# A list of expert tiles made in three parts between iterations, and three of eight zero-row stores moved to another engine

## The edit

VectorE makes the list in three iterations: the tails and `count_rest` in iteration 2, `find_experts` in iteration 3 and `find_rows` in iteration 4, each at the end of the iteration's own work. Three of the eight stores of zero rows are issued from ScalarE's queue, after its relu of iteration 3; SyncE keeps five, after its load of iteration 6.

```diff
+OTHERS = 3
...
                 if i == NI1 + SECOND[1][0] - 1:
-                    for e in range(E):
+                    for e in range(OTHERS, E):
                         store_tail(1, e)
...
                 if i == 2:
                     nc.vector.tensor_copy(t["tails"][:], filled[:]).then_inc(seated, 1)
                     count_rest(nc, t, link)
+                if i == 3:
                     find_experts(nc, t, link, SECOND[1], 2 * NI1, E, True, True)
+                if i == 4:
                     find_rows(nc, dve, t, link, SECOND[1], 2 * NI1, E, True, True, 5)
...
+            def store_other_tail(e):
+                act.wait_ge(seated, len(LATER) + 1)
+                row = nc.scalar.value_load(t["tails"][0:1, e:e + 1], min_val=0, max_val=E * REGION - RT)
+                nc.scalar.dma_start(queue[1][bass.ds(row, RT), :], t["nothing"][:, 0:W1]).then_inc(t["tails_stored"], 16)
...
                 if i < NI1 + 3:
                     slot(SLOTS - 3 + i - NI1)
+                if i == NI1 + 3:
+                    for e in range(OTHERS):
+                        store_other_tail(e)
```

## What the kernel has to compute

```python
logits = x_flat @ w_gate + b_gate
probs = softmax(logits)
route_p, route_idx = max(probs), argmax(probs)
h = relu(einsum('nd,edm->enm', x_flat, W1) + b1)      # 128 -> 512
y = einsum('enm,emd->end', h, W2) + b2                # 512 -> 128
out = y[route_idx, arange(n)] * route_p               # and x + out
```

## Where the time went without the edit

| what | us |
|---|---|
| median of three runs (lowest, highest) | 640.02 (639.88, 647.71) |
| profiled execution, its span | 639.63, 637.9 |
| TensorE busy in the span, VectorE, ScalarE, GpSimd | 531.2, 462.6, 350.4, 340.5 |
| longest gap of TensorE among the second experts, at 563.5 | 4.71 |
| SyncE's wait for the landing of the zero rows | 3.3 |
| granted clock of TensorE 560-565, 565-570, 570-575, 575-580 | 1.00, 0.69, 0.63, 1.00 |

### One profiled run, no edit

The page is one execution under the profiler, slowest core; times in us unless marked ns, Lnnn a source line. Parts: engine busy times, 40 slices in busy tenths (PEclk is TensorE's granted clock), DMA queues, the critical chain, the costliest instruction groups (busy, mean ns, idle before and its releaser), DMA issues.

```text
span 637.9 us, 15190 instructions
## 1 busy us (share of the span) xinstructions
PE 531.2 (83%) x4931; PEld 439.4 (69%) x4931; DVE 462.6 (73%) x1320; ACT 350.4 (55%) x894; POOL 340.5 (53%) x459
## 2 busy tenths in 40 slices
PE   3189998999999999886398989999995563879995
PEld 2146666676667666664297989999894452769995
DVE  5476777977998799765477586555789887686662
ACT  2014556655565546554164766666865665736762
POOL 2104444444457744674663777777863744455655
PEclk9999999999999999996699999999998778879999
DMA  6563444445444444408231322322783112444320
GB/s 166 112 147 78 102 103 104 101 100 104 100 105 125 125 101 101 100 27 305 69 93 48 94 84 81 97 80 82 208 320 84 67 51 84 132 140 138 101 77 18
DMA packets 59531, 69.44 MB, mean 109 GB/s; under 512 B 9241, under 2 KB 50657, under 8 KB 57148
## 3 DMA queue, kind: packets, MB, share of 16 engines
q1 hardware_dynamic: 51744, 53.01, 32.8%
q0 software_dynamic: 7168, 14.77, 6.9%
q10 hardware_dynamic: 540, 0.69, 0.6%
HBM read 45.31 MB, written 23.67 MB: 108 GB/s over the span
## 4 chain that ended last, share of the span: by engine, by line
DVE 16%; PE 14%; issue 8%; POOL 7%; DVEq 3%; ACT 2%; DMA 1%; SPq 0%; POOLq 0%; ACTq 0%
POOL expert_rows L1278 6%; PE y_ps_e L1862 6%; PE h_ps_e L1850 6%; DVEq L1409 3%; DVE wb_e L1413 3%; DVE x L1486 1%; POOL expert_queues L1130 1%; DVE stats L1490 1%; DVE yt_e L1419 1%; PE xT_ps_e L1838 1%; DVE xn_e L1515 1%; ACT hT_e L1696 1%; DVE mean L1500 1%; PE h_ps_e L1919 1%; ACT L1711 1%
## 5 line engine op out<-in xcount | busy, mean ns | idle before, releaser
L616 DVE TENSOR_REDUCE mx<-max_ps 128x2 f32<-128x512 f32 (+1 forms) x192 | 128.3, 687 | 50.7 <-PE max_ps L277 48.7
L1696 ACT ACTIVATE hT_e<-h_ps_e,wb_e 128x128 f32<-128x128 f32 x448 | 122.0, 387 | 29.2 <-PE h_ps_e L1850 27.8
L457 ACT ACTIVATE pT<-sc_ps 128x1536 f32<-128x1536 f32 x64 | 92.8, 1451 | 77.4 <-PE sc_ps L305 77.0
L1413 DVE COPY wb_e<-wpack 128x1156 f32 x112 | 84.0, 791 | 50.9 <-issue 36.8
L1850 PE MATMUL h_ps_e<-xT_e,wb_e 128*128 128x128 f32 x896 | 115.3, 284 | 2.0 <-ACT hT_e L1696 1.1
L1862 PE MATMUL y_ps_e<-wb_e,hT_e 128*128 128x128 f32 x896 | 111.4, 278 | 6.5 <-DVE yt_e L1426 4.7
L1850 PEld LDWEIGHTS h_ps_e<-xT_e,wb_e 128*128 128x128 f32 x896 | 109.7, 200 | 3.6 <-ACT xT_e L1687 1.7
L1862 PEld LDWEIGHTS y_ps_e<-wb_e,hT_e 128*128 128x128 f32 x896 | 106.5, 195 | 7.1 <-DVE yt_e L1426 4.9
L1278 POOL DMA_INDIRECT expert_rows<-yt_e,go_e x72 | 79.3, 1101 | 33.2 <-issue 18.8
L862 POOL TENSOR_TENSOR turn<-eps 128x1 f32<-128x1 f32 x64 | 12.5, 196 | 143.9 <-ACT pT L457 143.8
L58 POOL DMA_INDIRECT expert_queues<-rxr,rseats x64 | 65.7, 1027 | 26.8 <-issue 17.1
(11 more groups left out here) (283 smaller groups left out, 924.4 us busy)
## 6 DMA issues: line engine op xcount, KB each, us to landing
wpack<-in_wpack SPq DMA_DIRECT2D x2, 4112.0 KB, 15.1
parts_scratch<-parts SPq DMA_DIRECT2D x16, 384.0 KB, 3.0
xt_e<-expert_queues SPq DMA_DIRECT2D x40, 129.0 KB
xt_e<-expert_queues SPq DMA_DIRECT2D x72, 64.5 KB
wpack<-parts_scratch SPq DMA_DIRECT2D x24, 192.0 KB
kst<-parts_scratch SPq DMA_DIRECT2D x24, 192.0 KB
qst<-parts_scratch SPq DMA_DIRECT2D x72, 64.0 KB
wpack<-parts_scratch SPq DMA_DIRECT2D x63, 64.0 KB
```

Of the source, the lines that this page charges most:

```text
L457: nc.scalar.activation(pT[u][:], sc_ps[:].rearrange("p a s -> p (a s)"), ACT.Exp, scale=float(DH) ** -0.5).then_inc(probs_ready, 1)
L616: nc.vector.reduce_max(mx[:, s, h0:h0 + n], max_ps[:, (k + 1) % 2, :].rearrange("p (h k) -> p h k", h=n), axis=AX.X).then_inc(unit_reduced, 1)
L1413: nc.vector.tensor_copy(wb[i % 4][:, s, :], wpack[:, bass.ds(es[s], 1), :].rearrange("p a f -> p (a f)")).then_inc(w_ready, 1)
L1696: last = nc.scalar.activation(hT[i % 2][:, s, c, :], h_ps[h_bank(i)][:, s, c * RT:(c + 1) * RT], ACT.Relu, bias=wb[i % 4][:, s, FF + c:FF ...
```

## On the chip

New time over old: 1.0066, so slower.

The changed kernel takes 644.6 us (median of 20 runs) against 640.9 us of the kernel before on the same chips: ratio 1.0066, 95% interval 1.0048 to 1.0083, which is 3.1 to 5.3 us slower. Ratios and intervals are taken from the fast runs alone (a run over 1.5% above the fastest of its kernel counts as slow), so they need not equal the quotient of the medians beside them. The profiled execution took 645.35 us with a span of 643.6, against 639.63 and 637.9 before. Some 1.2 us of that pair's difference lies ahead of everything the change touches (the transpose of iteration 0 starts at 543.67 instead of 542.41), so the two traces are compared from a common event: the scan that ends `count_rest`, at 560.81 before and at 562.03 after.

A forecast was written before the change was run, and what follows sets the result against it. The prediction took TensorE to be bound by VectorE where the change acts. It summed 1.4 us (later load) + 2.7 us (low clock) = 4.1 us slower, predicting 643.9 us, range 639.4 to 645.8.

The forecast's parts named there:

- The old gap goes: TensorE's 4.71 us wait at `second` of iteration 3 vanishes, as finishing iteration 1's result can start at 561.0.
- The load comes later: Load of iteration 7 waits for the list's end; its transpose comes at about 577.9 instead of 576.50, 1.4 us later.
- the forecast's rows: VectorE's list end at 567.04, with two iterations of 3.44 us put ahead of `find_rows`' end: about 573.9.
- TensorE cannot pass the transpose: At iteration 7's transpose, `hidden` of iteration 6 stands behind it in order; TensorE drains at about 570, waits some 7 us.
- The low clock moves with the gap: On TensorE, the low clock moves behind the new gap and costs its 2.7 us again, now after the gate.
- The stores on ScalarE gain nothing: Zero rows land sooner, but the list then comes last, so moving stores to ScalarE gains nothing.
- ScalarE's delay of some 3.5 us: ScalarE's delay of some 3.5 us falls into TensorE's new gap.
- The other side: Loads land sooner after the list, short waits leave the clock up, only VectorE's pace is left: 637.5 us.

## Afterwards

### Why the prediction was right, and where a step was off

The forecast was 643.9 us, from a sum of +4.1 us; measured were 644.6 us against 640.9 before, a ratio of 1.0066 (1.0048 to 1.0083), and +4.52 us in the trace from the scan that ends the first part of the list to the last products.

**The main cause.** The load of iteration 7 of the second experts waits for the end of the list. VectorE's list work stayed the same, but two iterations of its own work were put between the parts, so the list ended 13.4 us after the scan instead of 6.2 us. TensorE had finished what it could and waited 7.51 us for that load, so the transpose of iteration 7 came 1.93 us later than before, and the work at the low clock behind the wait took 2.59 us more: together the 4.52 us. Shown by a run: with everything as in the change, VectorE's order included, and only iteration 7 taking its tiles from the earlier list, its load did not wait; the kernel took 639.98 us where the kernel before took 641.2 (ratio 0.9985, 0.9962 to 1.0008), and the stretch from the scan to the last products fell from 71.29 to 65.33 us. With the second and third part of the list both in iteration 3, the list ended 3.15 us sooner than in the change, and the loss was gone too (ratio 0.9987, 0.9961 to 1.0012). So it was not the splitting as such, but how late the last part ended.

**The old gap goes.** The forecast said that TensorE's wait of 4.71 us for the finishing of iteration 1's result would vanish with the split. It did; but 1.32 us came up at the product of iteration 4, behind `find_experts`, which the sum did not have. It cost nothing, since the wait for the load follows.

**The load comes later.** Forecast was 1.4 us later than before for the transpose of iteration 7; it was 1.93 us. This term was mis-sized: VectorE's iteration ahead of `find_experts` took 4.05 us (562.24 to 566.29), not the 3.44 read from the trace before, since 1.54 us instead of 0.90 passed ahead of its copies of weights. Some of this came back in the next iteration (3.37 us, 568.97 to 572.34) and in the pieces of the list, so the list ended 0.33 us later than the forecast's rows have it, counted from the scan. From the list's end to the transpose it took 4.18 us, where 4.07 had been taken from the load of iteration 0: 0.11 us more. The forecast's own rows add up to 577.99 and 1.49 us (567.04 + 2 x 3.44 + 4.07 - 576.50), not 577.9 and 1.4; with that the two differences make up the whole miss.

**TensorE cannot pass the transpose.** Forecast from its order of work, and seen: it runs nothing for 7.51 us, though `hidden` of iteration 6 had its weights at about 572.4. The Trainium skill, page "PSUM — Partial Sum Buffer", section "Engine vs sequencer instructions", says that matmuls start and complete in program order; this trace agrees.

**The low clock moves with the gap.** Forecast that the low clock would move behind the new wait and cost 2.7 us again; measured 2.59 us: behind the wait the transpose, `hidden` and `second` took 6.38 us and the same work an iteration later 3.79. The granted clock was 0.50 from 575 to 585, the lower of the two levels, 1.2 GHz, and 1.00 from 585 on. The Trainium skill, page "TensorE: Matmul & The Clock Gate", section "What's actually happening", has it that the clock is throttled by default and that activity releases it; this trace agrees, as the clock fell in the course of the wait of 7.51 us and came back while TensorE worked. That the size came so close is in part luck: the forecast took over the price of one gap, and in the kernel with the list left whole and three stores on ScalarE a gap of 4.21 us cost 1.72 us.

**The stores on ScalarE gain nothing.** Seen: with the split and all eight stores on SyncE the kernel took 644.86 us, and 71.28 us from the scan against 71.29. SyncE's longest wait in the changed kernel is 8.7 us for the list. One detail was off: the forecast put ScalarE's delay of some 3.5 us into the new gap, but ScalarE issued the stores from 561.85 to 564.94, before the gap opened at 572.14. TensorE was at work then and did not wait for ScalarE. With the stores moved and the list left whole the ratio was 0.9968 (0.9937 to 0.9998); 0.98 of the 1.06 us that its profile is shorter lie in a shorter stretch at the low clock, and whether the stores bring that stays open.

**The other side did not come.** The forecast named 637.5 us as the time if only VectorE's pace were left; that needed a load that lands sooner and a clock that stays up. The load took 4.18 us and the clock fell.

### What to carry to other kernels

Before cutting a serial piece of work up to fill an engine's slack, ask who waits for its last part, and not only who waits behind it on its own engine: here one iteration of VectorE's own work ahead of the last part put off by 3.15 us a load that stood next in TensorE's order. Or move the first use further off: one more iteration on the earlier list took the loss away. A gap of TensorE is to be priced with the slow stretch that follows it: here 1.7 to 2.7 us behind gaps of 4.2 to 7.5 us.

### What the runs showed that was not expected

The price of the low clock did not follow the length of the gap: it was 2.7 us behind the 4.71 us of the kernel before and 2.59 us behind the 7.51 us of the change. With iteration 7 on the earlier list, TensorE had waits of 1.52 and 2.51 us in place of 1.32 and 7.51; the product behind the second one still ran at the low clock, but for 3.47 us instead of 1.79, and the clock was back with the transpose after it: its price was 1.68 us instead of 2.59. And in the kernel with the list whole and the stores moved, a gap of 4.21 us, a little shorter than before, cost 0.98 us less. Each of these is one profile, and what sets the price stays open.
